# Dynamic 3x3 filters: filter tiles from plain fp32 matmuls, tap products summed by GpSimd and TensorE

**Profile.** One profiled execution on the slowest core, in us unless ns is written; L12 is line 12 of the kernel. 1 busy time (PEld: TensorE's weight loads), 2 busy tenths in 40 slices (PEclk: granted clock), 3 DMA queues, 4 the chain that ended last, 5 costly groups with the idle time before them and its releaser, 6 DMA issues.

```text
span 7511.9 us, 85903 instructions
## 1 busy us (share of the span) xinstructions
PE 5458.7 (73%) x21504; PEld 3223.7 (43%) x21504; DVE 5197.9 (69%) x9321; ACT 1698.8 (23%) x3918; POOL 4720.4 (63%) x3815
## 2 busy tenths in 40 slices
PE   7985669566897666955699766685569976669666
PEld 4543338333554334733355433472335543338333
DVE  8975568655897556855589756685558975558665
ACT  1112230223111233022311133302221112230222
POOL 7966652665796664266589667425558955542675
PEclk9997889788998888977899888897889987779878
DMA  0029981999003997299800398629980049981998
GB/s 30 0 73 223 216 176 43 220 231 210 5 0 96 215 224 153 58 227 216 205 3 0 102 220 226 140 70 210 226 204 0 0 111 205 204 168 37 221 230 204
DMA packets 719790, 1052.38 MB, mean 140 GB/s; under 512 B 420626, under 2 KB 486388, under 8 KB 716585
## 3 DMA queue, kind: packets, MB, share of 16 engines
q0 software_dynamic: 645120, 943.02, 57.7%
q1 hardware_dynamic: 74536, 107.83, 4.8%
HBM read 984.60 MB, written 64.57 MB: 140 GB/s over the span
## 4 chain that ended last, share of the span: by engine, by line
POOL 31%; issue 27%; DMA 21%; PE 9%; DVE 6%; ACT 3%; SPq 2%; POOLq 1%; DVEq 1%; ACTq 0%
DMA ARENA<-sampling_scratch,IDXS 20%; POOL ARENA L348 15%; PE PS L774 8%; POOL AB L322 5%; DVE AB L1055 5%; POOL DW L322 5%; POOL ARENA L322 4%; SPq L273 2%; ACT AB L485 2%; POOL LW L322 1%; POOL IDXS L344 1%; POOL ARENA L327 1%; DVEq L1055 1%; ACT XG L398 0%; DMA sampling_scratch<-ARENA 0%
## 5 line engine op out<-in xcount | busy, mean ns | idle before, releaser
L1055 DVE SCALAR_TENSOR_TENSOR AB<-ARENA,W,AB 114x256 f32<-114x256 f32 x6048 | 2440.7, 480 | 1762.3 <-ACT AB L485 1752.8
L348 POOL DMA_INDIRECT ARENA<-sampling_scratch,IDXS x2016 | 2730.3, 1354 | 937.6 <-POOL IDXS L344 474.5
L744 PE MATMUL PS<-AB,DW 128*128 128x448 f32 x4032 | 2220.6, 709 | 1478.8 <-ACT AB L493 1094.0
L744 PEld LDWEIGHTS PS<-AB,DW 128*128 128x128 f32 x4032 | 959.0, 250 | 2442.5 <-ACT AB L493 1154.4
L485 ACT ACTIVATE AB<-ARENA,W 114x256 f32<-114x256 f32 x2016 | 858.7, 496 | 3064.6 <-DMA ARENA<-sampling_scratch,IDXS 3064.6
L733 PE MATMUL PS<-SH,AB 114*128 114x114 f32 x4032 | 506.2, 268 | 292.5 <-DVE AB L1055 292.3
L344 POOL COPY IDXS<-IDX 114x4 int32 x504 | 98.1, 195 | 975.4 <-DVE AB L1055 560.4
L733 PEld LDWEIGHTS PS<-SH,AB 114*128 114x128 f32 x4032 | 445.3, 144 | 585.3 <-DVE AB L1055 439.7
L322 POOL TENSOR_TENSOR ARENA<-ARENA 118x768 f32<-118x768 f32 x224 | 407.1, 1840 | 210.7 <-DVE ARENA L919 208.4
L493 ACT ACTIVATE AB<-PS 128x448 f32<-128x448 f32 x1008 | 477.2, 523 | 34.7 <-PE PS L733 34.7
L322 POOL TENSOR_TENSOR AB<-AB 118x768 f32<-118x768 f32 x224 | 404.6, 1820 | 72.7 <-DVE AB L919 72.5
(11 more groups left out here) (109 smaller groups left out, 5423.9 us busy)
## 6 DMA issues: line engine op xcount, KB each, us to landing
sampling_scratch<-ARENA SPq DMA_DIRECT2D x224, 224.0 KB
ARENA<-sampling_scratch,IDXS POOLq DMA_INDIRECT x2016
DW<-in_dcn_wt SPq DMA_DIRECT2D x8, 2304.0 KB, 8.5
XC<-in_x SPq DMA_DIRECT2D x28, 448.0 KB, 10.3
out<-XC SPq DMA_DIRECT2D x28, 448.0 KB
LW<-in_dyn_wt SPq DMA_DIRECT2D x4, 2304.0 KB, 13.6
SPW<-in_span_wt SPq DMA_DIRECT2D x1, 784.0 KB
OW<-in_off_wt SPq DMA_DIRECT2D x2, 288.0 KB
```

The lines of the kernel that those rows point to most:

```text
L348: pool.indirect_dma_start(out=QUAD[r][t], out_offset=None, in_=quads, in_offset=bass.IndirectOffsetOnAxis(ap=IDXS[:, r, t:t + 1], axis=0), ...
L744: last = pe.matmul(PS[:, 6 + oh, 0:NPIX], DW[:, h, k * C + oh * P:k * C + (oh + 1) * P], SAMPT[k % RING][h], start=(k == 0 and h == 0), st ...
L1055: last = dve.scalar_tensor_tensor(out=SAMP[k % RING][t], in0=QUAD[k % RING][t][:, (c + 1) * C:(c + 2) * C], scalar=W4[:, c + 1, bass.ds(g ...
```

**Old kernel.**

| what | before |
|---|---|
| time, median of 3 runs (range) | 7514.61 us (7498.08 to 7592.3) |
| profiled execution: its time, its span | 7513.73 us, 7511.9 us |
| busy in the span: TensorE, VectorE, ScalarE, GpSimd | 5458.7, 5197.9, 1698.8, 4720.4 us |
| multiply of a filter tile on VectorE (L1129) | x504, mean 680 ns |
| add of a product into XC on VectorE (L1123) | x392, median 618 ns |
| sum of a pair on GpSimd (L367) | x112, mean 1389 ns |

**Reference program.**

```python
def _L2_conv_ref(x, W, b):
    K = 3
    PAD = (K - 1) // 2
    ...
    B, C, H, Wd = x.shape
    filters = jnp.einsum('bchw,oc->bohw', x, W) + b[None, :, None, None]
    filters = filters.reshape(B, C, K * K, H, Wd).transpose(0, 1, 3, 4, 2)
    patches = _extract_patches(x)
    return jnp.sum(patches * filters, axis=-1)
...
    x = x + _L1_conv_ref(_gn(x), L1_conv_offset_w, L1_conv_offset_b, L1_conv_dcn_w)
    x = x + _L2_conv_ref(_gn(x), L2_conv_W, L2_conv_b)
    x = x + _L3_conv_ref(_gn(x), L3_conv_weight, L3_conv_bias, L3_conv_p_weight, L3_conv_p_bias)
```

**Change tried.** A filter tile is now the sum of two plain fp32 matmuls, of the unsplit weights LW and the normalised image XG; all work on split parts is gone. GpSimd adds four pairs of the nine products of each half. TensorE then sums the four pairs and the ninth product in a PSUM bank per half, by five fp32 matmuls with the identity, placed between the filter matmuls of the following half; VectorE adds that bank to XC once per half. The products lie in 18 tiles of ARENA, and DW is loaded for the next deformable convolution as soon as the first one has ended.

```diff
-DRING = 6
-
-PAIRED = (1, 5)
-
-ADD_AFTER = {1: 0, 4: 2, 5: 3, 6: 4, 8: 6, 9: 7, 10: 8, 11: 9, 13: 11, 14: 12, 15: 13, 17: 15}
-ADD_LAST = (16, 17)
+FRING = 6
+NTERM = 5
+NPAIRED = NTERM - 1
+SUM_AFTER = (2, 3, 4, 5, 6)
...
-        with ExitStack() as released:
-            ARENA = released.enter_context(nc.sbuf_tensor("ARENA", [P, 2 * CH * HW], F32))
-            DW = released.enter_context(nc.sbuf_tensor("DW", [P, CH, TAPS * C], F32))
-            LW = released.enter_context(nc.sbuf_tensor("LW", [P, CH, TAPS * C], F32))
-        XHI, XLO = sb("XHI", [P, CH, HW], F32R), sb("XLO", [P, CH, HW], F32R)
-        WHI, WLO = sb("WHI", [P, CH, TAPS * C], F32R), sb("WLO", [P, CH, TAPS * C], F32R)
+        ARENA = sb("ARENA", [P, 2 * CH * HW])
+        DW, LW = sb("DW", [P, CH, TAPS * C]), sb("LW", [P, CH, TAPS * C])
...
-        DPROD = [AB[:, i * NPIX:(i + 1) * NPIX] for i in range(DRING)]
+        DPROD = [ARENA[:, i * NPIX:(i + 1) * NPIX] for i in range(CH * TAPS)]
...
-                sp.wait_ge(filt_ready, b * (NCHUNK * CH * TAPS) + NCHUNK * CH * TAPS)
+                sp.wait_ge(def_done, b * (2 * NG * CH) + NG * CH + CH)
...
-            def lower_parts(b):
-
...
-                    pairs(n)
-                pairs(NCHUNK - 1)
+            def pairs(b):
+                with pool.Fori(0, NCHUNK) as n:
+                    for oh in range(CH):
+                        for i in range(NPAIRED):
+                            m = oh * TAPS + 2 * i
+                            pool.wait_ge(dprod_ready, b * (NCHUNK * CH * TAPS) + n * (CH * TAPS) + m + 2 + FRING)
+                            pool.tensor_tensor(DPROD[m + 1], DPROD[m], DPROD[m + 1], ALU.add).then_inc(pair_summed, 1)
 
             with pool.Fori(0, B) as b:
                 add_products(b)
                 gather(b, 0)
-                lower_parts(b)
+                pairs(b)
...
-            def upper_parts(b):
-
...
-                            XG[:, h, bass.ds(n * RCH + PR, RCH), PC:PC + W], ACT.Copy)
-                    last.then_inc(xhi_ready, 1)
...
-                for m in range(CH * TAPS):
-                    oh, k = divmod(m, TAPS)
-                    cols = slice(k * C + oh * P, k * C + (oh + 1) * P)
-                    act.activation(WHI[:, :, cols], LW[:, :, cols], ACT.Copy).then_inc(whi_ready, 1)
...
-                with pe.Fori(0, NCHUNK) as n:
-                    pe.wait_ge(x_split, b * NCHUNK + n + 1)
...
-                                                 start=(i == 0), stop=(i == len(terms) - 1))
-                            last.then_inc(filt_ready, 1)
+                pe.wait_ge(dynw_in, b * 16 + 16)
+
+                def filt(n, m):
+
+                    oh, k = divmod(m, TAPS)
+                    pe.wait_ge(dprod_ready, b * (NCHUNK * CH * TAPS) + n * (CH * TAPS) + m + 1)
+                    for h in range(CH):
+                        last = pe.matmul(PS[:, m % FRING, 0:NPIX], LW[:, h, k * C + oh * P:k * C + (oh + 1) * P],
+                                         XG[:, h, bass.ds(n * RCH + PR, RCH), PC:PC + W],
+                                         start=(h == 0), stop=(h == CH - 1))
+                    last.then_inc(filt_ready, 1)
+
+                def add_term(n, oh, t):
+
+                    if t == 0:
+
+                        pe.wait_ge(dyn_done, b * (NCHUNK * CH) + n * CH + oh + 1)
+                    if t < NPAIRED:
+                        m = oh * TAPS + 2 * t + 1
+                        pe.wait_ge(pair_summed, b * (NCHUNK * CH * NPAIRED) + n * (CH * NPAIRED) + oh * NPAIRED + t + 1)
+                    else:
+                        m = oh * TAPS + TAPS - 1
+                        pe.wait_ge(dprod_ready, b * (NCHUNK * CH * TAPS) + n * (CH * TAPS) + m + 1 + FRING)
+                    pe.matmul(PS[:, 6 + oh, 0:NPIX], IDENT, DPROD[m], start=(t == 0), stop=(t == NTERM - 1))\
+                      .then_inc(term_added, 1)
+
+                def chunk(n, more):
+
+                    for m in range(CH * TAPS):
+                        oh, k = divmod(m, TAPS)
+                        filt(n, m)
+                        if k in SUM_AFTER:
+                            if oh == 1:
+                                add_term(n, 0, SUM_AFTER.index(k))
+                            elif more:
+                                add_term(n - 1, 1, SUM_AFTER.index(k))
+
+                chunk(0, False)
+                with pe.Fori(1, NCHUNK) as n:
+                    chunk(n, True)
+                for t in range(NTERM):
+                    add_term(NCHUNK - 1, 1, t)
...
-                total, npairs = NCHUNK * CH * TAPS, CH * len(PAIRED)
-                nadds = CH * TAPS - npairs
...
-                        dve.tensor_tensor(dst, DPROD[m % DRING], dst, ALU.add).then_inc(dyn_done, 1)
-                        added += 1
+                total = NCHUNK * CH * TAPS
+
+                def add_half(n, oh):
+
+                    dve.wait_ge(term_added, b * (NCHUNK * CH * NTERM) + n * (CH * NTERM) + (oh + 1) * NTERM)
+                    dst = XC[:, oh, bass.ds(n * NPIX, NPIX)]
+                    dve.tensor_tensor(dst, PS[:, 6 + oh, 0:NPIX], dst, ALU.add).then_inc(dyn_done, 1)
+
+                def half_stats(n, oh):
+                    dve.wait_ge(dyn_done, b * (NCHUNK * CH) + n * CH + oh + 1 + CH)
+                    stats_half(n, oh)
+
+                def chunk(n, more):
 
                     for m in range(CH * TAPS):
                         oh, k = divmod(m, TAPS)
                         dve.wait_ge(filt_ready, b * total + n * (CH * TAPS) + m + 1)
                         dve.scalar_tensor_tensor(
-                            out=DPROD[m % DRING].rearrange("p (r w) -> p r w", w=W),
-                            in0=PS[:, m % DRING, 0:NPIX].rearrange("p (r w) -> p r w", w=W), scalar=LB[:, oh, k:k + 1],
+                            out=DPROD[m].rearrange("p (r w) -> p r w", w=W),
+                            in0=PS[:, m % FRING, 0:NPIX].rearrange("p (r w) -> p r w", w=W), scalar=LB[:, oh, k:k + 1],
                             in1=XG[:, oh, bass.ds(n * RCH + (PR - 1 + k // 3), RCH), k % 3:k % 3 + W],
                             op0=ALU.add, op1=ALU.mult).then_inc(dprod_ready, 1)
-                        if m in ADD_AFTER:
-                            add(ADD_AFTER[m])
...
-                    chunk(n)
-                dve.wait_ge(dyn_done, b * (NCHUNK * nadds) + NCHUNK * nadds)
+                        if k == TAPS - 1:
+                            if oh == 1:
+                                add_half(n, 0)
+                                half_stats(n, 0)
+                            elif more:
+                                add_half(n - 1, 1)
+                                half_stats(n - 1, 1)
+
+                chunk(0, False)
+                with dve.Fori(1, NCHUNK) as n:
+                    chunk(n, True)
+                add_half(NCHUNK - 1, 1)
+                half_stats(NCHUNK - 1, 1)
```

More of the change, by code:

```diff
@@ L197, in build @@
         tap_done, def_done = sem("tap_done"), sem("def_done")
[L199 to L202, removed]
+        filt_ready, dprod_ready, pair_summed = sem("filt_ready"), sem("dprod_ready"), sem("pair_summed")
+        term_added, dyn_done = sem("term_added"), sem("dyn_done")
         block = ctx.enter_context(nc.Block())
@@ L509, in deform @@
                 group(NG - 1, False)
-            def upper_parts(b):
[L513 to L519, removed]
-                            XG[:, h, bass.ds(n * RCH + PR, RCH), PC:PC + W], ACT.Copy)
-                    last.then_inc(xhi_ready, 1)
-                chunk(0)
-                act.wait_ge(dynw_in, b * 16 + 16)
-                for m in range(CH * TAPS):
-                    oh, k = divmod(m, TAPS)
-                    cols = slice(k * C + oh * P, k * C + (oh + 1) * P)
-                    act.activation(WHI[:, :, cols], LW[:, :, cols], ACT.Copy).then_inc(whi_ready, 1)
-                with act.Fori(1, NCHUNK) as n:
-                    chunk(n)
             with act.Fori(0, B) as b:
@@ L540, in _ @@
                         norm(b, 2)
-                        upper_parts(b)
         @block.tensor
@@ L797, in _ @@
             dve.sem_inc(def_done, CH)
-            dve.sem_inc(dprod_ready, DRING)
+            dve.sem_inc(dprod_ready, FRING)
+            dve.sem_inc(dyn_done, CH)
             dve.wait_ge(weights_in, 16 * N_W)
```

**Predicted.** TensorE was taken to bound the dynamic stage: 241.5 + 2 + 1.7, about 245 us against 162.8, so 82.4 us more per image and 330 us in four, giving 7845 us, between 7795 and 7900.

**Outcome.** Change in run time: +5.0%.

| what | before | after |
|---|---|---|
| median time (range) | 7521.47 us (7487.11 to 7592.3) | 7907.65 us (7870.12 to 7957.84) |
| ratio, 95% interval | | 1.0502, [1.046, 1.0545] |
| span of the profiled execution | 7511.9 us | 7909.0 us |
| TensorE busy | 5458.7 us | 5798.8 us |
| VectorE busy | 5197.9 us | 4992.5 us |

The change makes the kernel about 5% slower: 386 us by the medians. The windows of image 1's dynamic stage answer to the earlier trace rows; columns as there.

The account below looks back on a forecast made before the run.

Parts of the forecast that it names:

- One fp32 matmul is two records: Deformable convolution's trace: 4032 records for 2016 fp32 matmuls, so about 0.75 us a matmul of 448 columns.
- The two parts: Dynamic stage, TensorE per image: 126 filter tiles of 1.5 us plus 70 identity matmuls of 0.75 us, 241.5 us.
- Relief of VectorE: Dynamic stage: VectorE drops to some 15 us of a 34.5 us chunk; it doesn't bind, so its relief pays nothing.
- The small terms: Dynamic stage: filters start some 3.7 us earlier, the end gains about 2 us, the half clock costs perhaps 2 us.
- half clock at the start of the stage: Dynamic stage's first matmuls on TensorE: running at half clock costs perhaps 2 us.
- the silent one: Whole kernel: the change acts in the dynamic stage alone, 82.4 us more per image and 330 us in four.

**Why the prediction was right, and where it stopped short.**

**The main cause.** The changed kernel is 5.0% slower (interval 4.6 to 5.45%) because TensorE bounds the dynamic stage and the change gives it more to do. A filter tile of two plain fp32 matmuls holds TensorE for 1.5 us, where six fp32r matmuls held it for 1.22 us, and 70 fp32 identity matmuls of 0.75 us per image come on top. From norm to norm the stage grew from 169 to 253 us in each of four images, 335.5 us in all.

**One fp32 matmul is two records.** The prediction counted 4032 records of the deformable convolution against 2016 matmuls in the code, and took 0.75 us for each matmul of 448 columns, not the 0.375 us between records. The trace after shows 504 records for 252 filter matmuls and 140 for 70 identity matmuls, and 267 records in 100 us at full clock. Against 0.2 us for an fp32r matmul of the same shape that is a factor of 3.7, so two fp32 matmuls cost more than six fp32r ones. The Trainium skill, page "FP8 and Floating Point Precision", section "TensorE Precision Notes", says that true FP32 takes four passes through the array; the measured factor of 3.7 comes near that. With only the identity matmuls turned to fp32r, their records fell from 140 to 70 per image and the stage from 253 to 216 us.

**The two parts add up.** The prediction had 126 filter tiles of 1.5 us and 70 identity matmuls of 0.75 us, 241.5 us of TensorE per image. With the filter tiles in plain fp32, but the products summed by VectorE and GpSimd as before, the stage took 203 us, 34 more than before and close to 126 x 0.28. The sums on TensorE brought another 50, close to 70 x 0.75 = 52.5 us less the 2.6 us by which the last statistics follow the last matmul sooner. No identity matmul waited for a pair (0.0 us of idle time before that group), and TensorE idled 4.3 us in the stage, all of it at the start. So next to nothing is left for waits.

**Relief of VectorE was worth nothing.** The prediction said that VectorE, close behind TensorE at 18.98 of 20 us, did not bind. With 10 of its 14 adds per chunk left out of the kernel before, TensorE finished the same 100 matmuls in 20 us and the stage went from 169.5 to 168.4 us in the mean. In the changed kernel VectorE is busy for 42 of 100 us and waits for TensorE.

**The small terms.** The prediction let the filters start 3.7 us earlier; they began 0.48 us after the image was normalised (1113.25 to 1113.73 us) where they had begun 3.88 us after it. It let the end gain about 2 us; from TensorE's last matmul to the last statistics 1.3 us pass (1359.67 to 1361.00) instead of 4.0. It put TensorE's half clock at the start of the stage at 2 us; TensorE took 245.9 us for 644 records, 4.4 us over 644 x 0.375, and the half clock is a part of that. All told the stage grew by 83.9 us per image, where 82.4 were forecast.

**What was mis-sized.** The forecast of 7845 us lies 63 us under the median of 7907.65, and that median stands just above the upper end of the range, 7900 (the ratio of 1.0502, taken of the 7514.61 us that the forecast started from, gives 7892). Of the 63 us, 7 lie in the time before, 7521.47 in the later runs, and 5.5 in the stage, where 330 us were forecast and 335.5 came. The other 50 lie outside it. The step that failed is the silent one, that the change acts in the dynamic stage alone and the rest of the kernel keeps its time.

In the two profiled executions the deformable convolutions were 65 us longer together, all but some 13 us of it in the gathers, which summed over eight stages to 4270 us before and 4321 us after. But they also summed to 4323 us in the kernel before with ten of VectorE's adds left out, and to 4257 and 4280 us in the changed kernel with its sums given back to VectorE and with its sums in fp32r. The medians agree: with the dynamic stages taken off, 6844 us are left before and 6894 us after, but 6886, 6848 and 6853 us in those three. That speaks for a spread between kernels and executions and against an effect of the change, and a range for the whole kernel has to hold that spread.

It is not settled, though: 335.5 us are 4.46% of 7521, just under the interval of the ratio. With the load of the next deformable convolution's weights, which the change starts earlier, put behind the last filter tile again the kernel took 1.0454 [1.0391, 1.0517] times the time before, 51 us less by the medians, which neither shows nor excludes that the earlier load costs some of it; the two kernels with 6848 and 6853 us load as early as the changed one. What the rest of the 386 us consists of stays open.

**What to carry to other kernels.**

Count the trace's matmul records against those in the code before a price is taken from them, and price a matmul by its format: here an fp32 one cost 3.7 times an fp32r one of the same shape, so that three split products in fp32r were cheaper than one plain fp32 product. Sums by identity matmuls are work for TensorE: where it is busy for all of the time, as here, each lengthens the stage by about what it takes, 50 us for 70 of them. An engine that is busy for 19 of 20 us need not be a bound: look whether the other one has any gap. And where a change is small beside the whole, compare its stage: here the rest, which the edits left alone but for one load, moved by some 50 us.

**What the runs showed of the hardware.**

GpSimd's sum of a pair, the same 128 x 448 fp32 operation throughout, became faster without being touched. It took 1.47 us in the median of the kernel before and 1.45 us with the fp32 filters alone, where VectorE adds products to XC, both from SBUF; with 10 of VectorE's 14 adds left out it took 1.16 us, and in the changed kernel, where VectorE's add reads PSUM and so does its multiply, 1.13 us:

```profile
L351 POOL TENSOR_TENSOR ARENA<-ARENA x224: 1124/1130/1136, 1120.7 to 7281.8; 128x448 f32<-128x448 f32 x112
```

This is the group's minimum, median and maximum in ns. The Trainium skill, page "GPSIMD Engine Reference", section "1. Specifications", says that GpSimd shares its SBUF interfaces with VectorE and contends with VectorE instructions that have two SBUF inputs; the four kernels agree.

Within the kernel before it shows too. The 84 pairs that began while VectorE ran an add took 1.46 to 1.48 us, the 28 that met no add 1.15 to 1.16 us, as on its timeline:

```profile
1138.70 0.62 DVE L1123 TENSOR_TENSOR XC<-AB,XC 128x448 f32 x1
1138.86 1.46 POOL L367 TENSOR_TENSOR AB<-AB 128x448 f32<-128x448 f32 x1 [3.29 <-DVE AB L1129]
...
1147.58 1.15 POOL L367 TENSOR_TENSOR AB<-AB 128x448 f32<-128x448 f32 x1 [4.82 <-DVE AB L1129]
```

The one that began second was the one that lost time. Beside these pairs the adds kept their 0.62 us. The 44 adds of that kernel that began while GpSimd was subtracting a split part took longer, 20 of them 0.70 us and 24 of them 1.33 to 1.38 us. Here the relief of GpSimd bought nothing, since GpSimd did not bind.
